# Fewer zero products on TensorE ahead of the first transposes and between two softmax passes

**Profiler page.** How to read it: one execution, slowest core, us unless ns; L and a number is a source line. 1 busy time by engine, 2 the same in 40 slices (tenths; PEclk the granted TensorE clock), 3 DMA queues, 4 the chain that set the end, 5 groups by cost and what they waited for, 6 DMA issues and landing times.

```text
span 180.9 us, 3175 instructions; the slowest of 8 cores (180.3 to 180.9 us)
## 1 busy us (share of the span) xinstructions
PE 173.0 (96%) x1155; PEld 116.6 (64%) x1155; DVE 111.2 (61%) x289; ACT 116.5 (64%) x220; POOL 51.5 (28%) x71
## 2 busy tenths in 40 slices
PE   7989999999999999999999999998999999899892
PEld 2534454453445555669999986787777776647891
DVE  2399999899942202572314163987758575384884
ACT  3739899889969797484453657558765673515530
POOL 4059996899960000006843110000000000000000
PEclk9999999999999999999999999999999999999999
DMA  5999800000007000948400000253000000000000
GB/s 145 230 337 327 285 7 5 4 0 0 0 5 228 33 4 7 268 149 174 87 4 0 0 0 5 58 117 87 0 4 0 0 0 0 4 0 4 2 0 29
DMA packets 4407, 11.80 MB, mean 65 GB/s; under 512 B 520, under 2 KB 2216, under 8 KB 3752
## 3 DMA queue, kind: packets, MB, share of 16 engines
q1 hardware_dynamic: 4392, 11.60, 22.7%
HBM read 9.09 MB, written 0.13 MB: 51 GB/s over the span
## 4 chain that ended last, share of the span: by engine, by line
PE 84%; DVE 8%; ACT 3%; issue 2%; DVEq 0%; ACTq 0%
PE ps L121 21%; PE ps L110 16%; PE ps L1224 8%; PE ps L1488 7%; PE ps L639 5%; PE ps L1465 5%; PE ps L738 4%; PE ps L694 4%; PE ps L1452 2%; PE ps L603 2%; PE ps L1453 2%; PE ps L1783 1%; DVE e1all L1659 1%; PE ps L613 1%; DVE On L1682 1%
## 5 line engine op out<-in xcount | busy, mean ns | idle before, releaser
L121 PE MATMUL ps<-zeros 128*128 128x512 bf16 x163 | 43.6, 399 | 1.2 <-DVE zeros L1073 1.2
L121 PEld LDWEIGHTS ps<-zeros 128*128 128x128 bf16 x163 | 14.9, 101 | 20.4 <-issue 7.2
L970 ACT ACTIVATE e1all<-ps,minv 128x512 f32<-128x512 f32 x32 | 20.4, 695 | 4.0 <-DVE minv L1091 4.0
L1556 ACT ACTIVATE e1all<-e1all,mn 128x768 f32<-128x768 f32 x16 | 15.0, 937 | 11.0 <-DVE mn L1659 10.8
L110 PE MATMUL ps<-XnTp,W1p 128*128 128x256 f32 x150 | 21.8, 290 | 0.1
L1143 DVE BATCH_NORM_STATS2 bst<-e1all 128x6 f32<-128x512 f32 x32 | 20.5, 681 | 0.7 <-ACT e1all L970 0.5
L1091 DVE TENSOR_REDUCE minv<-ps 128x2 f32<-128x1024 f32 x16 | 19.3, 1212 | 0.6 <-PE ps L639 0.5
L110 PEld LDWEIGHTS ps<-XnTp,W1p 128*128 128x128 f32 x150 | 18.9, 189 | 1.1 <-ACT XnTp L1253 0.5
L1261 ACT ACTIVATE e1all<-ps,late 128x256 f32<-128x256 f32 x32 | 12.5, 472 | 9.4 <-PE ps L110 9.4
L451 POOL TENSOR_TENSOR W1p<-W1raw,W1p 128x512 fp32r<-128x512 f32 (+1 forms) x10 | 15.5, 1545 | 0.8
L1224 PE MATMUL ps<-W,e1all 128*128 128x128 f32 x128 | 15.6, 276 | 0.0
(11 more groups left out here) (239 smaller groups left out, 309.2 us busy)
## 6 DMA issues: line engine op xcount, KB each, us to landing
W1raw<-in_eW SPq DMA_DIRECT2D x2, 1024.0 KB, 12.5
W<-in_eW SPq DMA_DIRECT2D x2, 1024.0 KB, 11.4
W1raw<-in_up SPq DMA_DIRECT2D x1, 1152.0 KB, 6.4
e1all<-in_wod SPq DMA_DIRECT2D x1, 832.0 KB, 8.6
e2all<-in_wqkv SPq DMA_DIRECT2D x1, 768.0 KB, 9.2
Kc<-e2all SPq DMA_DIRECT2D x2, 384.0 KB, 4.4
Kc<-Kc SPq DMA_DIRECT2D x1, 384.0 KB, 3.9
late<-in_late SPq DMA_DIRECT2D x1, 352.5 KB, 14.4
```

What stands on the lines that cost most here:

```text
L121: nc.tensor.matmul(t["ps"][:, bank, :], t["zeros"][:, 0:P], t["zeros"][:, :], start=True, stop=True)
L970: a = nc.scalar.activation(t["e1"][h % NE1ST][:, q, :], ps[:, 2 * (h % 2) + q, :], ACT.Exp, scale=-1.0, bias=t["minv"][h // GH][:, h % SID ...
L1556: nc.scalar.activation(e, e, ACT.Exp, scale=-1.0, bias=t["mn"][:, u % 2:u % 2 + 1], accum_out=t["den1"][:, u:u + 1]).then_inc(s["e_ready"], 1)
```

**Starting point.**

| | before |
|---|---|
| time, median of 3 runs | 182.69 us |
| profiled execution, its own time | 182.73 us |
| its span, slowest core | 180.9 us (cores 180.3 to 180.9) |
| granted TensorE clock | 0.996 to 1.000 |
| TensorE busy | 173.0 us (96%) |
| of that, zero products (L121) | 43.6 us, 163 of 399 ns mean |
| ScalarE, VectorE, GpSimd busy | 116.5, 111.2, 51.5 us |
| chain that ended last | PE 84%, DVE 8%, ACT 3% |
| L121 in that chain | 21% |

**Computes.**

```python
x = x + L0_xattn(layernorm(x), ctx, ctx)      # 256 queries, 512 keys, 16 heads of 8
# in L0_xattn, per head:
qk = einsum('bhqd,bhkd->bhqk', Q, K)
scores = qk / sqrt(dk)
probs = softmax(scores)                       # first pass
feats = stack([scores.mean(), scores.max(-1).mean(-1), var(probs, ddof=1).mean(-1)])
hidden = gelu(linear(gelu(linear(feats, w1, b1)), w2, b2))
t = exp(clip(linear(hidden, w3, b3), log 0.1, log 10))
attn = softmax(qk / (2 * t))                  # second pass
out = linear(attn @ V, Wo, bo)
# then: L0_ffn (8 experts), L1_xattn, L1_ffn (8 experts, 2 chosen, 1 shared)
```

**Patch.** Three of the zero products ahead of the first transposes go (12 become 9, and the wait for the first load stands behind them all). Between the passes three zeros go ahead of the products with the variance features of the second group, three ahead of the scores of head 6 and four ahead of those of head 7; the three behind head 7 change their bank and now wait for the bank of head 8 instead of the copy of the first output. VectorE makes that copy before it scales the temperatures of the second group.

```diff
@@ temperature1(i)
         if i:
             pe.wait_ge(s["e1_ready"], H0)
-            keep_busy(nc, t, 3, s2_banks(ALONE)[0])
         pe.wait_ge(s["f_ready"], i + 1)
@@ attention0_tensor
     pe.wait_ge(s["zeros_set"], 1)
-    keep_busy(nc, t, 10, 1)
+    keep_busy(nc, t, 9, 1)
     pe.wait_ge(s["first_loaded"], 16)
-    keep_busy(nc, t, 2, 1)
     pe.wait_ge(s["xn_ready"], 1)
@@ attention0_tensor, between the passes (g = 4)
-    score2_free(g + 2)
-    keep_busy(nc, t, 3, s2_banks(g + 2)[0])
     score2(g + 2)
     values1(0)
-    score2_free(g + 3)
-    keep_busy(nc, t, 4, s2_banks(g + 3)[0])
     score2(g + 3)
-    pe.wait_ge(s["ot0_out"], 1)
-    keep_busy(nc, t, 3, 6)
+    score2_free(g + 4)
+    keep_busy(nc, t, 3, s2_banks(g + 4)[0])
@@ attention0_vector
     temperature_log(1)
+    output_copy(0)
     temperature_scale(1)
     values1_out(0)
-    output_copy(0)
     values1_out(1)
```

**Forecast.** In both changed stretches dependence chains, not TensorE's own work, were taken to set the time, with ScalarE then the limit between the passes. Start 0.3 + middle 1.8 = 2.1 us, taken as 1.9: 180.8 us, range 180.2 to 182.1.

**Outcome.** Change in run time: -1.0%.

The kernel took 180.97 us (median of 4 runs, 180.33 to 181.45) against 182.65 us before (median of 4 runs, 182.60 to 183.33); the ratio is 0.990, 95% interval 0.9882 to 0.9918. That is 1.7 us faster. The four times fall in two pairs: 181.45 and 181.28 us, and 180.65 and 180.33 us.

A forecast was written before the change was run, and what follows sets the result against it.

The forecast's parts named there:

- The three zeros ahead of the variance features: Between the passes: without them the feature products start near 52.2, not 52.84; 0.65 us off the chain to the first exponential.
- The zeros at the scores of heads 6 and 7: Between the passes: removing seven zeros ahead of scores ScalarE waits for closes its gaps of 0.86 and 0.30 us.
- ScalarE's two idle times, 0.86 and 0.30 us: Second pass: ScalarE idle before the exponentials at 59.89 and 61.31, for scores that zeros delay; both close.
- from 61.31 on ScalarE runs without a gap: Second pass, from the exponential at 61.31 on: removing the last zeros buys nothing more.
- the copy that VectorE makes earlier: Between the passes: the moved copy fits into VectorE's wait for the inverse temperature; no gain assigned.
- The start: Ahead of the first transposes: nine zeros end near 5.05, transposes and everything behind them come 0.3 us sooner.
- The slow side: Start: TensorE's rate may rise some microseconds late after 0.8 us idle; kernel ends at about 183.8 us; chance of slower 0.07.
- the middle: Between the passes: 0.65 + 0.86 + 0.30 = 1.8 us from removing zeros.
- another 0.2 us taken off for waits that cost nothing: Allowance where waits for a score bank replace zeros: the sum of 2.1 us was taken as 1.9.

**Why the prediction came true in the sum and not in its parts.**

The main cause of the measured outcome: between the softmax passes thirteen zero products stood on the path that sets the end. With ten of them removed and three moved, with the help of a copy that VectorE makes earlier, into a wait that ends later than they do, the stretch from the transpose of the second group's maxima to the exponential of head 9 is 2.17 us shorter (12.10 to 9.93 us). With the change between the passes alone the kernel took 180.59 us, 2.18 us less than the 182.77 us of before. The shorter start gave some of it back: with nine zeros at the start and nothing else the kernel took 183.68 us, 0.9 us more. Whole, the change took 180.97 us against 182.65, which is 1.7 us and not 2.18 - 0.9 = 1.3: a late core was found by the spans in two of its four runs, and in eight of the nine with the short start alone.

- The three zeros ahead of the variance features. The prediction took 0.65 us off the chain through the Gelus. Measured: the products with the features came 0.75 us sooner after the maxima's transpose. The mechanism held; it was short by 0.1 us, as it had them start 0.25 us behind the features' end and they start 0.15 us behind it. In the chain of waits before the three zeros take 0.75 us. The exponential that this chain leads to is that of head 4, the first of the stretch and not of the pass; those of heads 0 to 3 come earlier.
- The zeros at the scores of heads 6 and 7. The prediction took ScalarE's two idle times, 0.86 and 0.30 us, as what would close. Both closed: the exponentials of heads 6 to 9 now start 1.0 us apart. The size was off: 1.39 us came, not 1.16. The profile counts an idle time from the end that it shows for one exponential, 1.11 us after its start, but exponentials that follow each other closely start 1.00 us apart, so each gap is 0.1 us more than it shows. Start-to-start distances, 1.97 and 1.42 against 1.00, give the right 1.39. With these zeros removed and the last three moved, and all else as before, the kernel took 181.39 us, 1.4 us less.
- The step that "from 61.31 on ScalarE runs without a gap", so that the removal of the last three zeros buys nothing. They were not removed but moved. Before, they took 0.75 us of the chain right ahead of the scores of head 8, so they were part of the second of the two gaps; after, they are in no line of it. The prediction took the copy that VectorE makes earlier as free and no more. But before, these zeros had to wait for that copy, which ended at 59.37 us, while now the scores of heads 8 and 9 start at 59.30 us. An estimate from these rows: left behind that wait, the three could start at 59.37 us, and the exponential of head 8, which before came 1.53 us behind their start (59.78 to 61.31), at about 60.9 us, 0.4 us sooner than before, where 1.39 us came. By this the earlier copy and the move give most of the gain at the scores; no run tried them apart from the seven zeros. Nor was it tried whether the three could go altogether.
- The start. The prediction had everything behind the transposes of the normed input 0.3 us sooner. This step failed. The transposes did come sooner, 5.39 against 6.28 us on the slowest core, but the first scores came later, 10.61 against 9.74 us. The step took the zeros for filler only and the rate of what follows for given. The traces show why it is not: with twelve zeros TensorE's products reach the 2.4 GHz level by about 7 us on each of 24 profiled cores; with nine, and TensorE idle for a while ahead of the transposes, one core of eight in the whole change's profile and two of eight with the nine zeros alone stayed at 1.2 GHz until about 10 us, and eight of nine runs of the latter had one to three late cores by their spans, against two of 19 runs of the kernel before; with five, the key products ran at 1.2 GHz on all eight cores, one core stayed there until about 15 us, and the kernel took 182.26 us, with no clear gain over before. In the stretches of slow products that were read the granted clock is 1.00; the level shows only in the durations, 0.43 us for 512 columns against 0.21.
- The Trainium skill, "TensorE: Matmul & The Clock Gate", in the part on the HAM clock gate, says of this that "the default state is throttled, and activity releases the throttle", and that the number of slow products varies from run to run with the same kernel. The traces agree with both. With fewer zeros more cores were late, as told above. And within one execution of the kernel before the twelve zeros took between 4.15 and 5.30 us on the eight cores; the latter is the time of twelve at 1.2 GHz.
- On cores whose rate rose in time the 0.3 us were not gained at the end either. The only run of the nine zeros alone without a late core took 182.69 us. On one such core the first scores came at 8.76 us, but VectorE waited 1.53 us for the context's load ahead of the first row minima, and the maxima's transpose came at 50.29 us, as before. The prediction had read the slowest core alone. On five of the eight cores of the kernel before VectorE waited for this load already (0.36 to 0.75 us), and on three TensorE waited for the normed input (0.38 to 0.75 us) with its twelve zeros done, so that fewer of them could not help there. How much each of the two waits takes in every run was not separated.
- The slow side was named rightly, a rate that rises late, but as a rival to the whole forecast at 183.8 us, three above it. It came about beside the gain: by the spans on one core in two of four runs of the whole change, which took 0.9 us more than the other two.

The predicted 180.8 us is thus close by luck, through errors that cancel: the middle sized 0.4 us too small (1.8 for 2.17, and by the estimate above part of it hangs on the earlier copy and the moved zeros, to which the prediction gave no share), another 0.2 us taken off for waits that cost nothing, and the start with the wrong sign.

**What to carry to other kernels.**

Filler products are judged one place at a time: behind the last wait on a path, each costs its 0.21 to 0.25 us, up to where the next limit takes over (here thirteen took 3.1 us of the chain and their going gave 2.2, as ScalarE then set the pace); inside a wait that something else ends, it stands in no line of the chain. What a gap on a serial engine is worth is best read from start-to-start distances of its instructions, compared with those where it runs dense. And where eight cores are timed by the slowest, one late core decides: look at all cores, and at several runs, before shortening the zeros ahead of the first products.

**What the runs showed of the hardware that was not expected.**

- The granted clock reads 1.00 in stretches where products of 512 columns take 0.43 us each, as those at the start do. For core 5 with nine zeros at the start and nothing else changed, by stretch (us from the start, its length; then for TensorE, its weight loads, VectorE, ScalarE and GpSimd the busy time and count, the granted clock, the share of the transfers and GB/s):

```profile
1.00:5.00 4.00, 3.81 (x9) 1.16 (x9) 0.83 (x5) 1.34 (x3) 1.79 (x4) 1.00 0.73 164
5.00:9.00 4.00, 2.97 (x9) 2.30 (x9) 1.34 (x6) 2.98 (x6) 0.00 (x0) 1.00 0.96 214
```

- The time at which the rate rises differs between cores of one execution that run the same program and start their zeros at the same 1.19 us: in the kernel before the twelve zeros took 4.15 us on one core and 5.30 us on another.
- On the three late cores of the two profiled executions with nine zeros, the nine took 4.02 us, all of them slow, and TensorE then idled (0.19 and 0.22 us on one, 0.87 and 1.03 us on the others). Seven other cores had nine slow zeros too and idle times up to 0.89 us, and were at 2.4 GHz by about 7 us. So slow zeros and an idle time behind them go with a late rise and do not settle it; what does is open.
